# A decoder of twelve sublayers: the two loops over the batches announce their branch back at the head of an iteration

## Chip and metric

One core of a Trainium2 chip. The metric is the device time of one execution in microseconds, the median of several runs.

## What is computed

Four layers on x [4, 512, 256], each of self-attention, cross-attention with a context [4, 512, 256], and a feed-forward part, each behind a layer norm and added to x. The third layer's feed-forward part routes each token to one of 8 experts.

```python
x = x + _L0_attn_ref(_layernorm(x, axis=-1), L0_attn_w_q, L0_attn_w_k, L0_attn_w_v)
x = x + _L0_xattn_ref(ctx_1024, ctx_1024, _layernorm(x, axis=-1), L0_xattn_Wv, ...)
x = x + _L0_ffn_ref(_layernorm(x, axis=-1), L0_ffn_sim_matrix, L0_ffn_gates, ...)
...
x = x + _L2_ffn_ref(_layernorm(x, axis=-1), L2_ffn_rms_w, L2_ffn_gate_w, ...)
x = x + _L3_attn_ref(_layernorm(x, axis=-1), L3_attn_Wqkv, L3_attn_Wout, L3_attn_bout)
x = x + _L3_xattn_ref(_layernorm(x, axis=-1), ctx_1024, ctx_1024, mask_BxS2_bf0, ...)
x = x + _L3_ffn_ref(_layernorm(x, axis=-1), L3_ffn_hasher_w, L3_ffn_keys, ...)
return x
```

## The kernel before

The batch is the outer loop. `run_layers` (line 2680) is called twice: loop 1 runs the nine sublayers up to the routing of L2_ffn for each of the four batches, loop 2 the last three sublayers. Between them the experts work on the tokens of all batches at once.
Inside, the work is cut into blocks (`Net.block`, line 115). At a block's end all five engines meet: each drains and signals, GpSimd collects the signals and releases them (line 120), then clears the semaphores of the block before (line 123). So nothing of a block starts before the slowest engine has left the one ahead of it. The order of work on an engine is that of the code.

The seam between two iterations is this. The last block of an iteration is `change_batch` (line 2639): TensorE turns the next batch's context (line 2657), ScalarE copies it out of PSUM (line 2664), VectorE copies the result and the next x (lines 2669 and 2672), SP stores the result (line 2648) and waits for that. In loop 1 an empty block follows, because the number of blocks in the body would otherwise be odd (line 2715). Then comes the closing branch, then the block of `clear_loads` (line 2674), in which GpSimd clears the semaphores of the loads (line 2678), and then `layernorm` (line 370): SP issues the weights of the next sublayer (line 409), VectorE starts on the statistics (line 414), TensorE on products that only keep it warm (line 108). When loop 1 is left, `clear_loads` is called once more, and the first transfer behind it is that of line 2735. Loop 2 is entered behind `change_batch()`, which stores nothing.

Of the kernel before, what the change touches and what calls it, by code (L numbers as in the profile page):

```python
# [73 lines left out]
def offsets(fields):  # L74
    at, out = 0, {}
    for name, width in fields:
        out[name] = (at, width)
        at += width
    return out, at
# [2473 lines left out]
def decoder(nc, x_d, ctx_d, mask_d, kmask_d, w1_d, w2_d, bias_d, earlier_d, consts_d, select_d, packs_d, ternary_d, kept_d, out_d,  # L2553
            batches=B):
    with ExitStack() as ctx:
# [17 lines left out]
        def spot_of(name):  # L2573

            before = {"L0_attn": "L2_ffn", "L3_attn": "L3_xattn"}.get(name)
            if before:
                at = pack_width(before)
                return arenas[0][:, at:at + pack_width(name)]
            return arenas[SUBLAYERS.index(name) % 2][:, 0:pack_width(name)]
# [13 lines left out]
        def start_fetches(x_from, b):  # L2593

            return [(x_loaded, x_next, x_from[b].rearrange("(t p) d -> p t d", p=P)),
                    (ctx_loaded, ct[:, :, :], ctx_d[b].rearrange("(t p) d -> p t d", p=P))]
# [38 lines left out]
        def change_batch(to=None, source=None):  # L2635

            output = source is xn
            with net.block() as (block, sem):
                out_ready, turned_done = sem("output copied"), sem("context transposed")  # L2640
                stored = sem("output stored")

                @block.sync
                def _(sp):
                    if output:
                        sp.wait_ge(out_ready, 1)
                    if to is not None:
                        sp.dma_start(to, source[:, :, :] if output else source).then_inc(stored, 16)
                        sp.wait_ge(stored, 16)
                    sp.wait_ge(first_loaded, 16)  # L2650

                @block.tensor
                def _(pe):
                    pe.wait_ge(ctx_loaded, 16)
                    for c in range(NC):
                        for t in range(NT):
                            mm = pe.transpose(net.psum[:, c, t * P:(t + 1) * P], ct[:, t, c * P:(c + 1) * P], net.ident)  # L2657
                        mm.then_inc(turned_done, 1)

                @block.scalar  # L2660
                def _(act):
                    for c in range(NC):
                        act.wait_ge(turned_done, c + 1)
                        act.activation(cc[:, c, :], net.psum[:, c, :], ACT.Copy)  # L2664

                @block.vector
                def _(dve):
                    if output:
                        dve.tensor_copy(xn[:, :, :], x[:, :, :]).then_inc(out_ready, 1)
                        dve.wait_ge(out_ready, 1)  # L2670
                    dve.wait_ge(x_loaded, 16)
                    dve.tensor_copy(x[:, :, :], x_next)

        def clear_loads():
            with net.block() as (block, sem):
                @block.gpsimd
                def _(pool):
                    pool.sem_clear(range(first_loaded.num, ctx_loaded.num + 1))

        def run_layers(sublayers, x_from, x_to):  # L2680

            blocks_start, parts = net.turn, None
            with nc.Fori(0, batches) as b:
                clear_loads()
                for s, name in enumerate(sublayers):
                    spot = spot_of(name)
                    W = {field: spot[:, at:at + n] for field, (at, n) in offsets(WIDTHS[name])[0].items()}

                    if s + 1 < len(sublayers):  # L2690
                        nxt, signal = sublayers[s + 1], loaded[(s + 1) % 2]
                    else:
                        nxt, signal = sublayers[0], first_loaded
                    fetches = [(signal, spot_of(nxt), packs_d[nxt])]
                    if s + 1 == len(sublayers):
                        fetches += start_fetches(x_from, b + 1)
                    if name == "L2_xattn":
                        fetches += [(mask_loaded, raw_mask, mask_d[b].rearrange("(t p) k -> p t k", p=P))]
                    need = (loaded[(s + 1) % 2], 16 * ((s + 2) // 2))
                    split = nxt in ("L0_ffn", "L1_ffn")  # L2700
                    if split:
                        around = ctx.enter_context(ExitStack())
                        both = net.sbuf("xc_parts", [P, 2 * NC, T], F32R, ctx=around)
                        parts = [both[:, 0:NC, :], both[:, NC:, :]]
                    norm = Norm(net, x, xn, xc, need, parts if split else None, nxt != "L1_ffn", both if split else None) if s + 1 < len(sublayers) else None
                    if s == 0:
                        layernorm(net, x, xn, xc, W.get("bo"), fetches=fetches)
                    start = Start(x) if s == 0 else Start(x, fetches, W.get("bo"))
                    BODIES[name](net, W, x=x, xn=xn, xc=xc, ct=ct, cc=cc, raw_mask=raw_mask, mask_loaded=mask_loaded, room=room, spot=spot,
                                 kmask=kmask_d, xr_d=kept_d["rows"], route_d=kept_d["routes"], b=b, parts=parts, norm=norm, start=start)  # L2710
                    if name in ("L0_ffn", "L1_ffn"):
                        around.close()
                        parts = None
                change_batch(x_to[b].rearrange("(t p) d -> p t d", p=P), xn)
                if net.turn != blocks_start:
                    with net.block() as (block, sem):
                        pass

        change_batch(ternary_d, arenas[1][:, 0:width])
        run_layers(early, x_d, kept_d["x_mid"])  # L2720
        clear_loads()
        with ExitStack() as phase:
# [17 lines left out]
            return_tokens(net, pos, weight, kept_d["answers"], kept_d["x_mid"], kept_d["x_late"], start_fetches(kept_d["x_late"], 0))  # L2740
        change_batch()
        run_layers(late, kept_d["x_late"], out_d)

# [186 lines left out]
```

## Time and profile before

| | us |
|---|---|
| median of 3 runs | 3714.96 |
| lowest, highest | 3712.09, 3715.58 |
| the profiled execution | 3708.26 |
| its span | 3706.6 |
| TensorE busy in it | 3134.1 (85%) |

The span goes from the first to the last instruction of the profiled execution. Starts are counted from its beginning. PE is TensorE, DVE VectorE, ACT ScalarE, POOL GpSimd, SP SyncE; a name with q behind it is that engine's queue of instructions.
### The profile page before, as it was taken

To read this page: it belongs to the slowest core of one execution; us is meant where nothing else is said; L and a number is where in the kernel's file an instruction comes from. 1 tells how busy PE (TensorE), PEld (TensorE's weight loads), DVE (VectorE), ACT (ScalarE), POOL (GpSimd) and SP (SyncE) were. 2 spreads that over 40 slices of the span, in tenths; PEclk is the share of its full clock that TensorE was granted. 3 is DMA by queue.
4 is the path that set the end of the run, shared out by engine and by line. 5 is a ranking of instruction groups with operands and counts; after the bars stand their busy time and mean duration, and the time that the engine had idled before them with its cause. 6 is when DMAs were issued, how large, how long until landed. Compare 5 with 4: busy or idle time off the path is not lost. (4 is left out here: it accounts for less than half of the span.)

```text
span 3706.6 us, 47547 instructions
## 1 busy us (share of the span) xinstructions
PE 3134.1 (85%) x18001; PEld 2011.6 (54%) x18001; DVE 1907.2 (51%) x4623; ACT 1225.3 (33%) x2323; POOL 422.8 (11%) x417
## 2 busy tenths in 40 slices
PE   4888899779889977988987898897695898888889
PEld 2465654537564544656454565644594554455555
DVE  3665555466565556645656655564111535344353
ACT  1523235252323424322443332253131423323142
POOL 1010201100020111001111101101102011111100
PEclk9989999889999989999998999998797999999999
DMA  4000100200010020001001001101675020201102
GB/s 158 35 29 25 73 12 1 99 15 15 25 73 12 1 99 15 15 25 73 12 32 68 15 15 45 65 1 46 246 302 195 1 97 10 97 9 66 41 14 89
DMA packets 53208, 210.04 MB, mean 57 GB/s; under 512 B 4976, under 2 KB 37616, under 8 KB 41328
## 3 DMA queue, kind: packets, MB, share of 16 engines
q1 hardware_dynamic: 48128, 199.64, 14.3%
q0 software_dynamic: 1536, 4.20, 0.3%
q8 instruction: 158, 2.59, 0.3%
q10 hardware_dynamic: 3312, 3.02, 0.2%
q14 instruction: 74, 0.61, 0.1%
HBM read 187.54 MB, written 19.29 MB: 56 GB/s over the span
## 5 line engine op out<-in xcount | busy, mean ns | idle before, releaser
L870 DVE TENSOR_REDUCE nmax<-psum 128x1 f32<-128x512 f32 (+3 forms) x768 | 391.7, 552 | 160.5 <-PE psum L746 130.5
L324 POOL TENSOR_TENSOR rstd<-rstd,consts 128x1 f32<-128x1 f32 x160 | 94.9, 600 | 1811.0 <-DVE rstd L285 1811.0
L108 PE MATMUL psum<-select 128*128 128x512 f32 x520 | 195.0, 490 | 50.8 <-PEq L120 50.8
L962 ACT ACTIVATE probs_odd<-psum 128x1024 f32<-128x1024 f32 x192 | 155.7, 811 | 224.9 <-PE psum L774 158.7
L741 PE MATMUL psum<-ks,qs 64*128 64x512 f32 (+3 forms) x768 | 173.5, 446 | 62.4 <-DVE nmax L870 60.8
L1941 ACT ACTIVATE exps<-exps,nmax 128x512 f32<-128x512 f32 x256 | 183.3, 716 | 71.4 <-DVE nmax L1887 70.9
L1887 DVE CUSTOM_DVE_ANT_0 exps<-psum,mrows 128x512 f32<-128x512 f32 x256 | 166.1, 689 | 67.9 <-PE psum L1834 64.7
L346 ACT ACTIVATE xc<-psum 128x256 f32<-128x256 f32 x144 | 55.5, 385 | 412.4 <-PE psum L331 412.3
L741 PEld LDWEIGHTS psum<-ks,qs 64*128 64x128 f32 x768 | 74.8, 187 | 204.7 <-DVE nmax L870 115.0
L962 ACT ACTIVATE probs_even<-psum 128x1024 f32<-128x1024 f32 x192 | 153.7, 811 | 93.4 <-PE psum L774 60.8
L788 PE MATMUL psum<-probs_even,v 128*32 128x512 f32 (+3 forms) x768 | 171.5, 526 | 0.7
L788 PE MATMUL psum<-probs_odd,v 128*32 128x512 f32 (+3 forms) x768 | 171.5, 526 | 0.0
L769 PE MATMUL psum<-qs,ks 64*128 64x512 f32 (+3 forms) x768 | 161.3, 411 | 6.8 <-ACT ks L928 5.9
L108 PEld LDWEIGHTS psum<-select 128*128 128x128 f32 x520 | 106.2, 227 | 70.7 <-issue 56.5
L1845 PE MATMUL psum<-consts,exps 128*128 128x128 f32 x1024 | 138.9, 278 | 4.0 <-DVE arena L1895 1.4
L1845 PEld LDWEIGHTS psum<-consts,exps 128*128 128x128 f32 x1024 | 109.4, 141 | 56.1 <-ACT exps L1941 39.8
L1856 PE MATMUL psum<-arena,v 128*64 128x512 f32 x512 | 134.8, 608 | 3.6 <-ACT arena L1954 3.2
L1205 PE MATMUL psum<-qkv_high,xc_parts 128*128 128x512 f32 x384 | 127.4, 407 | 0.0
L2458 PE MATMUL psum<-arena,hidden 128*128 128x256 f32 x512 | 119.6, 379 | 0.0
L1928 POOL TENSOR_TENSOR arena<-consts,inverse 128x1024 f32<-128x1024 f32 x32 | 60.8, 1899 | 495.8 <-PE psum L1865 289.0
L2446 PE MATMUL psum<-xc,arena 128*128 128x512 f32 x256 | 114.6, 595 | 0.0
L1895 DVE COPY arena<-psum 128x512 f32<-128x512 f32 x128 | 88.0, 688 | 46.2 <-PE psum L1856 39.7
(406 smaller groups left out, 6616.6 us busy)
## 6 DMA issues: line engine op xcount, KB each, us to landing
arena<-in_w SPq DMA_DIRECT2D x23, 1028.0 KB, 4.9
arena<-in_w SPq DMA_DIRECT2D x23, 1024.0 KB, 5.1
arena<-in_pack_L_ffn SPq DMA_DIRECT2D x4, 5184.5 KB, 16.8
arena<-in_pack_L_xattn SPq DMA_DIRECT2D x4, 4744.0 KB, 14.2
arena<-in_pack_L_ffn SPq DMA_DIRECT2D x4, 4120.0 KB, 12.3
arena<-in_pack_L_attn SPq DMA_DIRECT2D x5, 2432.0 KB, 8.7
arena<-in_pack_L_attn SPq DMA_DIRECT2D x9, 1280.0 KB, 6.5
arena<-ternary SPq DMA_DIRECT2D x4, 2184.0 KB, 8.5
```

Source lines behind the costliest of these rows:

```text
L108: pe.matmul(self.psum[:, bank, :], self.select[:, 0, :], self.select[:, 0:BANK // P, :], start=True, stop=True)
L741: mm = pe.matmul(net.psum[:, bank_of(s + j), 0:w], qs[half, p, qt * P:(qt + 1) * P], ks[half, p, 0:w], start=True, stop=not causal)
L769: mm = pe.matmul(net.psum[:, 3 + 2 * (n % 2) + j, lo:T], ks[half, p, kt * P:(kt + 1) * P], qs[half, p, lo:T], start=True, stop=not causal)
L788: mm = pe.matmul(net.psum[u * PITCH:(u + 1) * PITCH, 7, lo:T], v[:, kt, 4 * g + u, :], probs((2 * g + u // 2) * steps + kt)[:, u % 2, lo:T ...
L870: dve.tensor_reduce(nmax[:, p, qt, n % 2:n % 2 + 1], net.psum[:, bank_of(s), 0:w], AX.X, ALU.max, negate=True).then_inc(row_read, 1)
L962: act.activation(probs(n)[:, :, lo:T], net.psum[:, first:first + 2, lo:T], ACT.Exp, scale=scale).then_inc(probs_done, 1)
L1205: mm = pe.matmul(net.psum[:, 2 * slot(n) + h, :], parts[src][:, c, t * P:(t + 1) * P], w[:, j, at:at + BANK], start=c == 0 and i == 0, sto ...
L1845: mm = pe.transpose(net.psum[:, 4 + j, kt * P:(kt + 1) * P], e[:, m % ring, kt * P:(kt + 1) * P], net.ident)
L1856: mm = pe.matmul(net.psum[half, 6, :], v[:, kt, 2 * p + j, :], turned[p % 2][:, kt, j, :], start=kt == 0, stop=kt == NT - 1, tile_position ...
L1887: dve.tensor_tensor_reduce(e[:, m % ring, :], net.psum[:, 2 * (u % 2) + j, :], mrows[:, u % NT, :], -DK ** -0.5, 1e20, ALU.add, ALU.min, n ...
L1941: act.activation(e[:, m % ring, :], e[:, m % ring, :], ACT.Exp, bias=nmax[:, m % ring:m % ring + 1], scale=-1.0, accum_out=total[:, p % 2, ...
L2458: mm = pe.matmul(output(t), hidden[:, n, t * P:(t + 1) * P], W["up"][:, n * D:(n + 1) * D], start=n == 0 and t % 2 == 0, stop=n == chunks ...
```

## The change

```diff
             blocks_start, parts = net.turn, None
-            with nc.Fori(0, batches) as b:
+            with nc.Fori(0, batches, hint_back_edge=True) as b:
                 clear_loads()
```

TensorE, around the head of loop 1 (line 425 is its part of `layernorm`, and of `clear_loads` TensorE has nothing); the changed program against the one before:

```order
 L120 UNCONDITIONAL_BRANCH
 L2684 UNCONDITIONAL_BRANCH
+L2684 BRANCH_PREFETCH_HINT
 L425 UNCONDITIONAL_BRANCH
 L108 MATMUL psum<-select 128x512 x12
```

The loop's first instruction on TensorE is now the announcement; all behind it stands one place later.

GpSimd, around the head of loop 1 (ISA at line 123 is the clearing of a block's semaphores, the next one, at line 2678, that of `clear_loads`):

```order
 L120 UNCONDITIONAL_BRANCH
 L2684 UNCONDITIONAL_BRANCH
+L2684 BRANCH_PREFETCH_HINT
 L121 UNCONDITIONAL_BRANCH
 L123 ISA
```

GpSimd executes the announcement ahead of its two clears, on which the end of the `clear_loads` block waits.

## Rows read from the trace of the kernel before

**Rows 1.** The page: span, and the busy time of TensorE.
```profile
span 3706.6 us, 47547 instructions
...
PE 3134.1 (85%) x18001; PEld 2011.6 (54%) x18001; DVE 1907.2 (51%) x4623; ACT 1225.3 (33%) x2323; POOL 422.8 (11%) x417
```

**Rows 2.** Line 414 by its source: idle time before it, releaser, us and times.
```profile
  PEq L120: 54.6, 8
```

**Rows 3.** Timeline of SP, loop 1's four seams: start, us, engine line operation.
```profile
681.75 0.37 SPq L2648 DMA_DIRECT2D x_mid<-xn  x1
689.81 0.37 SPq L409 DMA_DIRECT2D arena<-in_pack_L_xattn  x1
...
1316.43 0.37 SPq L2648 DMA_DIRECT2D x_mid<-xn  x1
1324.25 0.36 SPq L409 DMA_DIRECT2D arena<-in_pack_L_xattn  x1
...
1951.36 0.37 SPq L2648 DMA_DIRECT2D x_mid<-xn  x1
1959.17 0.36 SPq L409 DMA_DIRECT2D arena<-in_pack_L_xattn  x1
...
2586.26 0.37 SPq L2648 DMA_DIRECT2D x_mid<-xn  x1
2590.82 0.36 SPq L2735 DMA_DIRECT2D earlier<-in_earlier  x1
```

**Rows 4.** Timeline of SP, the three seams of loop 2 that go back.
```profile
3065.73 0.40 SPq L2648 DMA_DIRECT2D out<-xn  x1
3073.00 0.36 SPq L409 DMA_DIRECT2D arena<-in_pack_L_xattn  x1
...
3279.31 0.40 SPq L2648 DMA_DIRECT2D out<-xn  x1
3286.51 0.35 SPq L409 DMA_DIRECT2D arena<-in_pack_L_xattn  x1
...
3490.17 0.40 SPq L2648 DMA_DIRECT2D out<-xn  x1
3497.68 0.35 SPq L409 DMA_DIRECT2D arena<-in_pack_L_xattn  x1
```

**Rows 5.** SP's waits in the whole span: us in total, times, longest.
```profile
SPq L120 <- DMA x_mid<-xn: 9.9, 4, 2.5
```

**Rows 6.** DMA queues from 1955.3 to 1959.1 (packets, MB, share), 3069.2 to 3072.9, 1959.1 to 1970.
```profile
q8 instruction: 1, 0.02, 1.5%
q14 instruction: 2, 0.02, 1.5%
...
q8 instruction: 1, 0.02, 1.6%
...
q8 instruction: 1, 0.02, 0.7%
```

**Rows 7.** DMA queues from 3073 to 3283.
```profile
q8 instruction: 10, 0.16, 0.3%
```

**Rows 8.** Timeline at the entry to loop 2.
```profile
2859.53 0.60 ACT L2664 ACTIVATE cc<-psum 128x512 f32<-128x512 f32 x1 [0.26 <-PE psum L2657]
2861.05 0.34 SPq L409 DMA_DIRECT2D arena<-in_pack_L_xattn  x1
```

**Rows 9.** Stretches with busy us, granted clock, DMA share and GB/s; then the timeline.
```profile
682.00:690.00 8.00, 0.97 (x5) 0.60 (x5) 0.45 (x2) 1.20 (x2) 0.00 (x0) 0.50 0.22 72
...
3066.00:3073.00 7.00, 0.00 (x0) 0.00 (x0) 0.00 (x0) 0.30 (x1) 0.00 (x0) 0.60 0.24 78
...
3073.05 5.14 PE L108 MATMUL psum<-select 128*128 128x512 f32 x12 [7.43 <-PEq L120]
...
3076.22 2.35 DVE L420 TENSOR_SCALAR xn<-x,mean_var,rstd 128x256 f32<-128x256 f32 x4 [1.48 <-POOL rstd L398]
```

**Rows 10.** Timeline behind loop 1: TensorE's first work.
```profile
2601.00 0.80 PE L2132 MATMUL psum<-hot,consts 128*128 128x128 f32 x2 [13.65 <-DVE hot L2152]
```

## The prediction

> **What bounds the kernel now.** The page comes first. TensorE is busy 85% of a span of 3706.6 us [rows 1], so in general it sets the time. The change touches no matmul, however, only the seam between two iterations of a loop over the batches, so what counts is what the engines do there. I looked next at the groups by line: VectorE's first work of an iteration, line 414, is preceded by 54.6 us of idle time in eight places [rows 2], and TensorE's warming products at line 108, which stand at the same places, by about as much. Eight is two loops times four batches. At these places no engine works; the seam lies wholly on the path.
>
> Then I read SP's queue in order of time across each seam, from the store of a batch's result (line 2648) to the first transfer of whatever comes next. Loop 1 shows three seams that go back to its head and one exit that falls through [rows 3]; loop 2 shows three that go back [rows 4], and its fourth is the end of the program. The reader should see that the same steps take 8.06, 7.82 and 7.81 us when the loop goes back, but 4.56 us when it is left. The store isn't the reason: SP waits 2.5 us at most for it, all four times [rows 5].
>
> What is different shows in the DMA queues [rows 6]. In the 3.8 us after the closing branch of the third seam nothing moves except instruction code: one block on q8 and two on q14. At a seam of loop 2 it is a single block on q8. Code that is run through in a line is fetched too, 10 blocks of q8 in the 210 us of one iteration of loop 2 [rows 7], without a gap of this kind anywhere in it. So the branch back waits for code that has already been dropped, and the code ahead doesn't. q8's blocks go with TensorE's long program, q14's with the shorter ones; that is my reading, as the rows name no engine.
>
> **The change part by part.** It removes no work. It adds one instruction at the head of each iteration on each of five engines: 2 loops x 4 iterations = 8 executions on an engine. What it can take away is the wait for the code.
>
> Loop 1, going back against leaving: (8.06 - 4.56) + (7.82 - 4.56) + (7.81 - 4.56) = 3.50 + 3.26 + 3.25 = **10.01 us** [rows 3]. Both ways hold the end of change_batch, an empty block, the block of clear_loads and the start of the next block.
>
> Loop 2 has an even number of blocks and no empty one, so its floor is lower. The entry to loop 2 prices one: ScalarE's last work ends at 2859.53 + 0.60 = 2860.13, and SP's first transfer of the loop starts at 2861.05 [rows 8]. These 0.92 us hold two ends of blocks (change_batch's and clear_loads'), 0.46 each. The floor is 4.56 - 0.46 = 4.10, and the three seams are 7.27, 7.20 and 7.51 [rows 4], thus 3.17 + 3.10 + 3.41 = **9.68 us**. Together 19.69 us.
>
> Two things come off. A branch that is taken costs something even with its code in place. No row shows it; it is bounded by 0 below and above by a seventh or so of the 0.92 us, since SP's and POOL's queues run seven or eight instructions in it: 0.12 us. I take the upper end, 6 x 0.12 = 0.7. The new instruction is bounded likewise, 0 to 0.12 us; an engine that isn't the last to arrive at the block's end hides it, so I take half, 8 x 0.06 = 0.5. **The sum: 19.7 - 0.7 - 0.5 = 18.5 us gained.**
>
> What else moves: everything behind a seam starts some 3 us earlier, SP's weight transfer for the second sublayer too, and keeps its distance from what it feeds, since all of it is counted from the loop's head. The new instruction shifts the code behind it by one place (two in loop 2). That changes where one block of code ends and the next starts; the fetches in a line are hidden now and have whole microseconds of work in front of them, so I cost this at nothing, and at 3.3 us, one seam's wait, for each place at which that cover should fail.
>
> TensorE's clock: from 3066 to 3073, with no matmul, the granted clock was 0.60 [rows 9], a mixture of 2.4 and 1.2 GHz; it fell while the engine was idle for 7.4 us. With 4 us idle it may fall later or not at all. The prize is bounded by the rows: the twelve products of line 108 end at 3073.05 + 5.14 = 3078.19, while the first of the four tiles that TensorE waits for is ready by about 3076.22 + 2.35/4 = 3076.8. So at most 1.0 us before the transposes and little behind, 3 us over three seams of loop 2. In loop 1 the clock is at 1.2 GHz already while TensorE turns the context, before the seam's wait (0.50 granted from 682 to 690 [rows 9]), so a shorter wait can't keep it up. I take 0 and keep 3 us for the low end.
>
> At the exits the announced branch isn't taken. If the head's code was brought in instead of the code behind the loop, that must be fetched late. Behind loop 1 it is covered: TensorE is idle for 13.65 us there until the routes are in [rows 10]. Behind loop 2 the program ends. I take 0, and 3.3 us for each engine that would ask only once it runs out.
>
> One rule stands beside this. The Trainium skill, "Runtime: NRT & Kernel Launch", section "Instruction fetch mechanics", says that prefetch of instructions is purely sequential and that a taken branch to code outside the resident window waits for a DMA of it. The waits at the seams agree with its second half. Taken strictly, its first half leaves nothing for an announcement to do, and the sum by it would be +0.5 instead of -18.5; that is the second rival.
>
> **The forecast.** The profiled execution took 3708.26 us, its span 3706.6; it would become 3689.8. The median of the three runs is 6.7 us above it, 3714.96, and I deduct the same: **3696.5 us**, 0.5% less. Its own range goes down by the clock's 3 us, the 1.2 us of costs and 3 us of spread between runs (3712.09 to 3715.58) to 3689, and up by one late fetch and the spread to 3703.
>
> **The rivals.**
>
> Part of it only (0.14). The announcement brings the block of the head itself, but one engine still arrives late at each seam of loop 1, where three blocks are fetched instead of one [rows 6], or the exit costs one or two late fetches. For it: the engines meet at the block's end, so the slowest decides. Against: in a line the same fetches are hidden for all engines at once, and the exit's are covered as above. Losing loop 1's share alone gives 3714.96 - 9.7 + 1.2 = 3706.5; one or two late fetches at the exit give 3700 to 3703. I put it at 3699 to 3708.
>
> Nothing (0.16). The chip forgets what it was told 200 or 600 us before the branch, or fetches only in a line. The head is resident when it is announced, so acting at once would be empty. Time: 3714.96 + 0.5 = 3715.5.
>
> Slower (0.08). The announced block holds a place from the head on, and the block that would be fetched ahead at that place comes late, once in each iteration. Eight late fetches of 3.3 us are +26 us; with the seams' gain kept, 3714.96 + 26.4 - 18.5 = 3723, without it 3741. It decides if the fetch happens when the announcement is executed and not near the branch; then it would also repeat at every block behind the head, and cost much more. Against: at a seam the block behind the head's is fetched right after the jump today (the last of [rows 6]), and line 108 runs on without a gap [rows 9].
>
> **How the numbers follow.** Forecast 0.62, part 0.14, nothing 0.16, slower 0.08. Forecast and part leave 0.24 outside, so the range must reach over "nothing" with its spread: 3689 to 3717. About 7.4 us, 0.2%, is what a measurement of this kernel can tell from no change. Faster by more than that: 0.62 and nearly all of 0.14, 0.74. Within it: 0.16 and the rest of part, 0.18. Slower: 0.08.
>
> **What would show it.** In the profile of the changed kernel: from line 2648's transfer to line 409's, 4.7 to 4.9 us in loop 1 and 4.2 to 4.5 in loop 2; no code block on q8 or q14 in the microsecond behind the closing branch but one before it; 54.6 us of idle time before line 414 down to some 36. Seams as long as before mean "nothing"; seams short in loop 2 alone mean "part"; short seams with new idle time some microseconds behind the heads mean "slower". The forecast is wrong if the total falls by less than 14 us though the seams are short, for then the time comes back somewhere in the bodies, or if the seams keep any block of code between branch and first work.

## The result and the profile after

The changed kernel takes 3683.36 us, the median of 4 runs (3679.68 to 3686.16), against 3713.53 before (now the median of 4 runs): 30.2 us less, a ratio of 0.9916 with the interval 0.9898 to 0.9934. That is outside the stated range of 3689 to 3717, on the fast side. The profiled execution has a span of 3682.7 us, 23.9 less than [rows 1].

SP's timeline at the seams (start, us, engine line operation), the same places as [rows 3] and [rows 4]:

```profile
679.98 0.37 SPq L2648 DMA_DIRECT2D x_mid<-xn  x1
684.92 0.37 SPq L409 DMA_DIRECT2D arena<-in_pack_L_xattn  x1
...
1308.11 0.37 SPq L2648 DMA_DIRECT2D x_mid<-xn  x1
1312.99 0.36 SPq L409 DMA_DIRECT2D arena<-in_pack_L_xattn  x1
...
1935.75 0.37 SPq L2648 DMA_DIRECT2D x_mid<-xn  x1
1940.64 0.36 SPq L409 DMA_DIRECT2D arena<-in_pack_L_xattn  x1
...
2567.65 0.37 SPq L2648 DMA_DIRECT2D x_mid<-xn  x1
2572.31 0.36 SPq L2735 DMA_DIRECT2D earlier<-in_earlier  x1
...
3047.81 0.41 SPq L2648 DMA_DIRECT2D out<-xn  x1
3052.26 0.36 SPq L409 DMA_DIRECT2D arena<-in_pack_L_xattn  x1
```

Going back now takes 4.94, 4.88 and 4.89 us in loop 1, where leaving takes 4.66, and 4.45, 4.41 and 4.43 in loop 2. The trace also keeps the branch itself: TensorE's compare-and-branch took 3.3 to 3.7 us at the six seams before and takes 0.35 to 0.39 us now. Between the closing branch and the first work no code block moves any more. Behind the head, from 1940.6 to 1946, these two rows of the DMA queues follow while the engines already work:

```profile
q8 instruction: 1, 0.02, 1.1%
q14 instruction: 2, 0.02, 0.7%
```

Before, there were as many blocks in the wait and again as many behind the head (from 1959.1 to 1970, one of q8 [rows 6] and two of q14). The page counts 153 blocks on q8 in the whole program, where the page of before has 158, and 67 on q14 instead of 74:

```profile
q8 instruction: 153, 2.51, 0.3%
...
q14 instruction: 67, 0.55, 0.0%
```

From 1900 to 1940, the end of the third body, q8 brings one block, as it did at this place before. So the head's block seems to come instead of the one next in line, and not in addition; the rows don't name a block's content. The count on q8 fits: one block less at each of the six seams, one more behind the exit of loop 1. The idle time ahead of line 414 answers to [rows 2]:

```profile
  PEq L120: 36.9, 8
```

The span divides at SP's transfers: a body goes from line 409 to line 2648, a seam from there to the next line 409. In us, before and after, one profile each:

| | before | after | difference |
|---|---|---|---|
| six seams | 45.7 | 28.0 | -17.7 |
| four bodies of loop 1 | 624.8, 626.6, 627.1, 627.1 | 622.2, 623.2, 622.8, 627.0 | -10.4 |
| four bodies of loop 2 | 204.7, 206.3, 203.7, 205.3 | 203.5, 208.1, 204.9, 204.9 | +1.4 |
| before loop 1, between the loops | 56.9, 274.8 | 57.8, 276.6 | +2.7 |

The seams gave nearly what was forecast. The surplus sits in the bodies of loop 1, where the change has removed nothing. It starts in the first body, ahead of any branch back. There the two programs run alike up to about 309 us, and then TensorE's clock differs. The stretches 309 to 313 and 323 to 327 (busy us of PE, PEld, DVE, ACT, POOL, then granted clock, DMA share, GB/s), before:

```profile
309.00:313.00 4.00, 3.77 (x28) 1.48 (x28) 1.12 (x4) 1.83 (x2) 0.00 (x0) 0.57 0.00 0
323.00:327.00 4.00, 4.00 (x36) 1.57 (x38) 1.01 (x3) 1.42 (x2) 0.00 (x0) 0.57 0.00 0
```

and after:

```profile
309.00:313.00 4.00, 3.55 (x48) 1.93 (x50) 2.37 (x9) 1.83 (x2) 0.00 (x0) 1.00 0.00 0
323.00:327.00 4.00, 4.00 (x48) 1.83 (x48) 2.20 (x5) 1.59 (x3) 0.00 (x0) 1.00 0.00 0
```

At 2.4 GHz TensorE starts 48 matmuls in a stretch in which it started 28 or 36 with the clock mostly at 1.2 GHz. The two dips cost 2.9 us: in VectorE's start times the changed kernel is 1.4 us late at 248 us, about 1.0 us late ahead of the dips, and 1.9 us early behind them.

What may have moved the engines against the clock shows 209 us behind the head, in GpSimd's first work after the end of a block, line 697. Before:

```profile
266.60 0.95 POOL L697 MEMSET spread<- 128x1024 f32 x1 [2.42 <-POOLq L120]
```

After:

```profile
267.65 0.95 POOL L697 MEMSET spread<- 128x1024 f32 x1 [2.06 <-POOLq L120]
```

GpSimd needs 0.36 us less for the same end of a block, and since it releases all others there, they all start 0.36 us earlier. No work was taken from it; only its code stands one place later. The DMA queue shows a difference at the same place: in all five profiles in which GpSimd doesn't announce in loop 1, a code block on q14 starts 0.3 to 0.4 us behind this row's start; in the nine in which it does, none moves there.

Do the bodies follow the clock in general? The traces of all 14 profiles, the experiments' included, give 56 bodies of loop 1, from 621.0 to 627.6 us. Against the time that the clock stood at 1.2 GHz inside the body, 54 to 74 us, they rise by 0.34 us for each us, with a correlation of 0.96. For the 56 bodies of loop 2 it is 0.36 us and 0.97. This is a correlation; no run set the clock by itself.

### The profile page after: what moved, and what is told of

It is laid out like the page before. It is cut to its first block and busy times, and to the rows that moved or that the text cites. A ratio compares the mean times of both kernels' runs of the same rounds, so it can differ in the third digit from the quotient of the medians.

```text
span 3682.7 us, 47587 instructions
## 1 busy us (share of the span) xinstructions
PE 3121.5 (85%) x18001; PEld 2005.2 (54%) x18001; DVE 1907.1 (52%) x4623; ACT 1223.6 (33%) x2323; POOL 421.9 (11%) x417
## 6 DMA issues: line engine op xcount, KB each, us to landing
arena<-in_pack_L_ffn SPq DMA_DIRECT2D x4, 4120.0 KB, 12.5
```

## The experiments

Theory A says that the moved code brings a fixed surplus over the seams' gain. Theory B looks for it in chance, or in another engine than GpSimd, as each expectation says. Theory C came with the last group of runs: the seams give the same always, and the rest is how often TensorE's clock dips inside the bodies. The expectations count a body up to its closing branch, about 4 us more than here: their 626.3, 627.3 and 631 are 622.3, 623.3 and 627 in the tables.

**e1_same.** No edit.

> The kernel before, unchanged, for a second profile of it and to see how far two samples of the same program lie apart. Theory A (the change saves the waits at the seams, 18.9 us by the traces, and the other 11 us of the 30 measured are something that the new code does to the bodies of the loops): ratio 1.000 within 0.001, bodies of 628 to 632 us between the seams of loop 1 as in the first profile. Theory B (chance in how TensorE's clock is granted makes up the 11 us): spans of this program spread over more than 8 us, from 3706 to 3716, and the bodies differ from those of the first profile by as much as the changed kernel's do.

Ratio 1.0002 (0.9989 to 1.0015). Its 12 runs reach from 3704.6 to 3722.7, so the three to four runs from which the first times came were far too few to show the spread. Bodies of loop 1: 625.5, 623.6, 627.1, 627.0. So the same program has bodies of 623.6 and of 627: they come in steps, and one step down occurs without the change as well. B's spread is there, and more of it; yet the first body is 625 again, not 622.

**e2_loop1_only** and **e3_loop2_only.**

```diff
-            with nc.Fori(0, batches) as b:
+            with nc.Fori(0, batches, hint_back_edge=sublayers is early) as b:
```

and `sublayers is late` for the other.

> Only loop 1 announces its branch back. Seams alone: its three waits of 3.1 to 3.3 us go, so -9.5 us, 3704 against 3713.5. If the whole gain of 30 us hangs on the seams in proportion (1.6 us for each us of seam), -15, 3698. If it hangs on loop 1's long bodies (three of 630 us), it is more than -20.

> Only loop 2 announces its branch back. Seams alone: -9.5 us, 3704 against 3713.5. In proportion to the seams: -15, 3698. If the rest hangs on loop 1's bodies, no more than -10.

Loop 1 alone: ratio 0.9935 (0.9917 to 0.9952), -24 us (-21 between the medians); seams of loop 1 4.9 us, of loop 2 7.2 as before; bodies of loop 1 622.3 and three times 623.2. Loop 2 alone: 0.9987 (0.9972 to 1.0002), -4.8 us; its seams 4.5 us, and bodies of loop 1 of 625.4, 626.9, 623.6 and 627.0. The seams do what they should in each loop by itself. The surplus goes with loop 1's announcement. Loop 2's bodies are 210.6, 210.4, 210.5 and 207.3 in that profile, against 203.7 to 206.3 in the first one of before, and so eat the gain of its seams: its six seams together are 8.5 us shorter than before, its 12 runs 4.4 us faster in the mean.

**e4_hint_and_delay**, over the changed kernel:

```diff
-        def clear_loads():
+        def clear_loads(delayed=False):
             with net.block() as (block, sem):
+                if delayed:
+                    @block.vector
+                    def _(dve):
+                        dve.tensor_reduce(net.rstd[:, :], arenas[1][:, 0:4 * 768].rearrange("p (a n) -> p a n", a=4), AX.X, ALU.max)
```

with `clear_loads(True)` at the head of the loop. Nobody reads the result.

> Both loops announce the branch, and VectorE reads 3072 columns in the block of clear_loads (a reduction whose result nobody uses, about 3.2 us), eight times, so that TensorE is idle at the seams as long as before. If a microsecond of seam is worth a microsecond: 3683.4 + 8 x 3.2 = 3709. If it is worth 1.6 (the clock falls more when TensorE is idle longer): 3683.4 + 41 = 3724. If the extra 11 us come from elsewhere, 3709 too, though TensorE's idle time is that of before.

Ratio 0.9996 (0.9983 to 1.001). The mean of its 12 runs is 3712.7, 23 us above that of all 22 runs of the changed kernel (3689.5, see e9), where its profile is 25 us longer at the six seams and the two entries. So a microsecond of seam costs about one, not 1.6. The seams are 8.3 and 7.6 us long, longer than before the change, and still the bodies of loop 1 are 622.5, 623.3, 623.2 and 623.2. A TensorE that idles longer at the seam does not make them slow; my first idea of the surplus falls.

**e5_gpsimd_only, e6_all_but_gpsimd, e7_tensor_only.** `Fori` is replaced by a loop written out with the same instructions, in which only some engines announce:

```diff
+        marks = {e: nc.mark_branch_hint_location(e) for e in every if e in hinted}
...
+        for e in every:
+            back = nc.engines[e].br_lt(turns, n, on_true=f"{name}_loop", on_false=f"{name}_end")
+            if e in marks:
+                back.branch_hint(marks[e])
```

> Only GpSimd announces its branches. It fetches no code at the seams, so these stay: nothing is gained there. Its code behind the heads moves by one place, though. In three profiles without the announcement in loop 1 GpSimd takes 0.44 us between two instructions of a block's end, 209 us behind the first head (0.17 in the later iterations), and in three profiles with it 0.09; the bodies of loop 1 measure 627.5 to 631.1 us without and 626.3 to 627.3 with it (one of twelve 631.1). Theory A (GpSimd's code, moved by one place, makes the surplus, by way of the clock that is granted later in the body): the 0.44 us is gone, first body 626.3, the others mostly 627.3, time 8 to 14 us below before. Theory B (the surplus belongs to the seams or to another engine): bodies of 629 to 631, time within 3 us of before.

Ratio 0.9991 (0.9975 to 1.0006), seams of 7.5 to 8.3 us as before. In its profile the end of the block is short again, and the two dips are gone:

```profile
266.32 0.95 POOL L715 MEMSET spread<- 128x1024 f32 x1 [2.06 <-POOLq L138]
```

```profile
309.00:313.00 4.00, 4.00 (x46) 1.83 (x46) 1.88 (x5) 2.18 (x3) 0.00 (x0) 1.00 0.00 0
```

The first body is 621.0 us, but the others are 626.8, 626.8 and 623.4, and the time lies 3 us lower, not 8 to 14, which is within the noise of no change. Theory A holds for the first body and fails for two others and for the total.

> The other four engines announce their branches, GpSimd doesn't. The seams shorten as in the changed kernel (4.1 to 0.8 us between branch and line 414), 18.9 us in all. Theory A: the 0.44 us in GpSimd stays, the first body is 629.4 and the others 628 to 631: 18 to 22 us below before, near the blind forecast. Theory B: the full 30 us.

Ratio 0.9948 (0.9928 to 0.9969), -20 us in the mean of 6 runs; seams 4.9 and 4.4 to 4.5. GpSimd's slow end of a block is back, and with it the clock below 2.4 GHz for part of that stretch, and a first body of 625.4 (the others are 622.9, 626.7 and 623.0, two of them shorter than theory A has them):

```profile
267.63 0.95 POOL L715 MEMSET spread<- 128x1024 f32 x1 [2.42 <-POOLq L138]
```

```profile
309.00:313.00 4.00, 3.62 (x32) 1.53 (x32) 2.08 (x7) 1.83 (x2) 0.00 (x0) 0.70 0.00 0
```

The time is near the forecast's 18.5 us, and theory A's for this kernel. It doesn't separate the theories by itself: the mean is 3.4 us above that of the changed kernel's 22 runs, with two standard errors of 5.6.

> Only TensorE announces. Loop 2's three seams need no other code and shorten by 3.1 to 3.4 us each. In loop 1 VectorE and ScalarE still fetch theirs and arrive 0.03 and 0.25 us ahead of TensorE in the third seam, so its seams stay: 3.7 to 3.9 us from branch to line 414. Theory A: 9.5 us below before and bodies of loop 1 as before. Theory B (TensorE's announcement makes the surplus): 20 or more below.

Ratio 0.9965 (0.995 to 0.9981), -13 us. Loop 2's seams are 4.3 to 4.5 us, as in the changed kernel. Loop 1's are 7.44, 7.24 and 7.17, only 0.6 us shorter: from 1954.8 to 1958.5 one block on q8 and two on q14 still move.

```profile
q8 instruction: 1, 0.02, 2.2%
q14 instruction: 2, 0.02, 1.7%
```

TensorE isn't held up by its own code, but by VectorE's and ScalarE's at the next end of a block: in the trace's records TensorE arrives there at 1955.72, ScalarE at 1957.73 and VectorE at 1958.07. All seams together are 10.8 us shorter than before (34.9 against 45.7), so little or no surplus is left. That is nearer to theory A's 9.5 than to theory B's 20.

**e8_changed_again** and **e9_changed_third**, the changed kernel, on two different chips.

> The changed kernel again, for a second profile and on the same chip as the three above. 28 to 32 us below before; first body 626.3, the others 627.3 with at most one of 631.

> The changed kernel a third time. Its waits at the seams are 18.5 us shorter in both of its profiles; the time fell by 30 us in the first measurement (4 runs) and by 22 in the second (12 runs). Theory C (the seams give 18.5 us always, the rest is how often TensorE's clock is at 1.2 GHz inside the bodies, and varies from run to run and from one measurement to the next): anywhere from 17 to 31 us, with a mean granted clock above 0.940 where it is over 25 and below where it is under 22. Theory A (a fixed surplus of 11 us from moved code): 28 to 32.

0.9954 (0.9937 to 0.9971) and 0.9923 (0.99 to 0.9947). The first expectation fails: 12 runs from 3677.6 to 3712.0, 22 us below before by the medians. The second, 28 us below at a mean granted clock of 0.943, falls as theory C has it; theory A's 28 to 32 would hold it too, and it is e8 that speaks against a fixed surplus. The seams are the same to 0.1 us in all three profiles. In the 22 runs of this program, each run's span and mean granted clock are known. The time at the lower level is 2 x (1 - clock) x span, from 389 us in the fastest run to 497 in the slowest; against it the span rises by 0.29 us for each us, with a correlation of 0.98. So the spread of this program goes with its clock nearly throughout; for 85 runs of before it is 0.30 us and 0.86. The mean of the 22 runs is 3689.5 us, against 3713.2 for 85 runs of before: 23.6 us less, with two standard errors of 4.3. That takes the runs as independent; the means of the three samples (3683.1, 3693.6 and 3685.5) lie further apart than it would suggest.

**e10_loop1_again.**

> Only loop 1 announces, again. The first time it gave 21 to 24 us where its seams give 9.5, at a mean granted clock of 0.942. Theory C: 9 to 22, and bodies of loop 1 in the profile of 625 to 627.5 us with few of 631. Theory A: 20 to 24 again.

0.9954 (0.9938 to 0.9969), -18 us from medians, where the first time gave -21 by the same measure. That is theory C's range. Both samples, 16 runs, are 19.3 us below before (two standard errors 3.5), still more than the 9.0 that loop 1's seams give in either profile.

**e11_hint_short_delay** and **e12_hint_half_delay**, e4 with `4 * 96` and `4 * 384` columns.

> The changed kernel, with VectorE reading 384 columns in clear_loads' block, about 0.45 us, eight times. By its own length it costs at most 3.6 us over the changed kernel. Theory C (what counts besides is where a body stands when the clock is granted): bodies of loop 1 jump in steps of about 3.5 us, between 627 and 631, in some iterations, and the time lies 4 to 15 us above the changed kernel. If bodies and granted clock stay as they are: 3 to 4 us above.

> The same with 1536 columns, about 1.65 us, eight times: 13 us by its own length. With the bodies as in the changed kernel the time is 13 us above it; under theory C 8 to 25 above, and not on a straight line between the delays of 0.45 and 3.3 us.

0.9943 (0.993 to 0.9957) and 0.9949 (0.9932 to 0.9966). The means of their 6 runs each are 3693.3 and 3693.9, 3.8 and 4.4 us above the changed kernel's 22 runs and 7.8 and 8.4 above the 6 of e9, measured together with them. The second has seams 7.2 us longer (38.0 against 30.8 in all) and costs nothing more. Against the 22 runs e12 misses both of its figures, 13 us and 8 to 25; against e9's six, with two standard errors of 9.5, it can't be told. e11 fits either of its figures. The bodies of loop 1, from one profile each, and the seams of loop 1 ahead of them:

| kernel | seam of loop 1 | bodies of loop 1 |
|---|---|---|
| changed (three profiles) | 4.9 | 621.0 to 622.2, then 622.8 to 623.3, the last 627.0, 623.2 or 626.5 |
| e11 | 5.5 | 621.2, 625.8, 626.4, 622.5 |
| e12 | 6.7 | 623.3, 621.0, 621.7, 621.1 |
| e4 | 8.3 | 622.5, 623.3, 623.2, 623.2 |
| before (two profiles) | 7.8 to 8.1 | 624.8 and 625.5, then 623.6 to 627.1 |

A seam 0.6 us longer than the changed kernel's goes with two bodies of 626, one 1.8 us longer with three between 621 and 622. The work in them is the same; the time at the lower clock is not: 70 us in those two of e11, 54 to 59 us in those three of e12.

## Why the prediction was wrong

**What bounds the seam** was read rightly. The engines waited for code, and the announcement removes the wait; e2 and e3 show it for each loop, e7 shows that in loop 1 three engines' code is needed and not TensorE's alone.

**The sum over the seams** forecast 18.5 us. The profiles give 17.7, against either profile of before (45.7 and 28.0). The lengths forecast, 4.7 to 4.9 and 4.2 to 4.5 us, were met by 4.88 to 4.94 and 4.41 to 4.45, and the idle time before line 414 fell to 36.9 where 36 was given. The two small costs taken off, 0.7 and 0.5, came out somewhat larger together: the seams lie 28.0 - 26.0 = 2.0 us above the floors of 4.56 and 4.10, and going back costs 0.2 to 0.25 us more than leaving.

**The exits** were costed at nothing, and loop 1's leaves little in the seam: 4.66 us against 4.56. But the stretch between the loops is 276 to 281 us in the three profiles against 275 in the two of before, and part of that stands right behind the exit. VectorE's first work there, before and after:

```profile
2600.57 0.17 DVE L2151 COPY weight<-routes 128x16 f32<-128x16 f32 x1 [13.75 <-DMA routes<-routes]
```

```profile
2582.94 0.17 DVE L2151 COPY weight<-routes 128x16 f32<-128x16 f32 x1 [14.73 <-DMA routes<-routes]
```

In the first 12 us behind the closing branch a code block moves on q8 in every profile in which TensorE announces in loop 1, e7's too, and none in the others. So code moves there that didn't before, as the prediction feared, and the 13.65 us with which it covered it grew by 1.0. That the one comes of the other is argued, not shown: e2 and e3, of which only e2 announces in loop 1, differ by 0.2 us over the whole stretch (275.9 and 275.7).

**The step that failed is the one on TensorE's clock**, "I take 0 and keep 3 us for the low end". It looked at the clock only at the seams, for the products of line 108. There it was right: at loop 2's first seam the twelve take 4.41 us instead of 5.14, and the next products but the transposes (line 823) start no earlier after SP's transfer, 7.7 us instead of 7.5. The clock acts in the bodies: it dips there for 3 to 14 us at a time, the attention at 309 and 323 us among the places, and some 0.3 us of every us at the lower level is lost.

What is left beside the seams is 23.6 - 17.7 = 5.9 us by the 22 runs, give or take 4; in the four runs of the first result, 30.2 - 17.7 = 12.5. The granted clocks bear this out roughly: the mean time at the lower level is 480 us in the 85 runs of before and 437 in the 22; 18 of these 43 us lie in the seams that became shorter (36.9 us at the lower level in the six seams of the first profile, 18.5 now), and the other 25, at 0.3 us each, are 7.5 us. Of this the stretch between the loops gives back some.

The spread was mis-sized with it. The prediction took 3 us from three runs; the 22 runs reach over 37 us, and half of them lie inside the stated range, half below it. That all four runs of the first result fell below it is in part the luck of that sample. Had the clock been sized as a spread from the start, the low end would have been some 15 us lower.

**The step beside it** is "I cost this at nothing" for the code that moves by one place. It was not a price but a gain here, and not a fetch of 3.3 us: 0.36 us at one end of a block, in GpSimd, and with it 2.9 us in the same body through two dips of the clock. All nine profiles with GpSimd's code moved in loop 1 have 2.06 us in the row of line 697 and a first body of 621.0 to 623.3; all five without have 2.42 or 2.43, both dips, and 624.7 to 625.5. The first body stands ahead of every seam, and e5 and e6 part this from the other engines' announcements. That GpSimd's next block of code begins between the two instructions fits the block on q14 behind it, but no row says so. That the 0.36 us makes the dips go away is argued as well: e11 has the 2.06 us, a dip at 310 us all the same, and a first body of 621.2. And it is the first body only; in the mean of 12 runs e5 gains 2.8 us, with two standard errors of 4.1.

**The rivals.** "Nothing" is out, and with it the strict reading of the Trainium skill, "Runtime: NRT & Kernel Launch", section "Instruction fetch mechanics", that prefetch is purely sequential: the code of a loop's head is in place here before the branch to it, which takes TensorE 0.35 to 0.39 us instead of 3.3 to 3.7. "Slower" is out: the seams are short and the bodies behind them no longer. "Part" is out as well for the time, but the late engine appears in e7, which loses most of loop 1's share when VectorE and ScalarE aren't told, and the late block at the exit in every profile with TensorE told.

**What stays open.** The 16 runs with loop 1 alone keep a surplus of about 10 us over their seams, the 12 with loop 2 alone fall 4 us short of theirs, and e5, e6 and e7 have surpluses of 4 us and less. The two loops add up (19.3 + 4.4 = 23.7 against 23.6), and so do GpSimd and the other four (2.8 + 20.3 = 23.1), so the total needs no effect of both together; but it isn't known why the surplus goes with loop 1. These sums have errors of several us, too: whether loop 1's short seams and GpSimd's moved code help only together, or whether these samples fell luckily, 6 to 16 runs with a spread of 5 to 10 us can't say. Nor was it tried to hold the clock up through the attention parts, which would price the dips by themselves.

## What to carry to other kernels

A loop whose head is no longer in place when the branch goes back to it pays at every such branch: here 3.1 to 3.5 us over leaving the loop, of which the announcement took away 2.8 to 3.1, once for all engines, as long as one of those that meet at the next end of a block waits. It shows as idle time of all engines behind a loop's last block, with nothing on the DMA queues but code; tell all engines of the branch, not only the largest. And where TensorE's clock changes level many times in a run, a shift of half a microsecond can go with other dips: take the granted clock of every run beside its time, and price a change at the place where it acts before crediting it with the total.

## What the runs showed of the hardware

One program of 3.7 ms, with its seams alike to 0.1 us, ran between 3675.2 and 3712.0 us, in line with the mean granted clock of 0.947 to 0.933. The announcement itself costs little: its own record lasts 0.03 to 0.06 us in the traces. On GpSimd, which needs no code at the seams, it came with seams of 47.2 us in all instead of 45.7 (e5), and with all five engines announcing, going back took only 0.25 us more than leaving.
